# Mixer stage of a two-layer adaLN network: seven paired additions instead of five, and the softmax sums moved

### What is the reference?

```python
# 512 positions, 8 tokens each; 16 heads of 16 channels
q, k, v = split(h @ Wqkv.T + bqkv)              # [pos, head, token, 16]
Xc, Yc = q.T - mean(q), k.T - mean(k)           # mean over the 8 tokens
c = einsum('bhiT,bhjT->bhij', Xc, Yc)
corr = clip(c / sqrt(sum(Xc*Xc) * sum(Yc*Yc)), 0, 1)
corr = softmax(corr, axis=-2)                   # over i
attn = einsum('bhtd,bhde->bhte', v, corr)
x = x + gate * (attn @ Wout.T + bout)
h = layernorm(x) * (1 + cb) + sb                # and the router's logits of h
```

### What does the change do?

Products 2 and 3, 5 and 6, and 11 and 12 of the correlations are paired; before, only 10 and 11 were. The pairs of the attention (18, 21, 24, 27, each with the next) stay. The adding tree of the softmax denominators, which used the front of `squares`, gets a buffer of its own, so that ScalarE's squaring of the next round's q and k no longer waits for it; its four additions move from place 17 to place 24, and the reciprocal from 18 to 26.

```diff
+        tree = r.sb("tree", [P, HEADS, HD // 2, HD])
...
-        PAIRED = (10, 18, 21, 24, 27)
+        PAIRED = (2, 5, 11, 18, 21, 24, 27)
...
                     act.wait_ge(qk_ok.sem, qk_ok.at(nxt))
-                    if s is not None:
-                        act.wait_ge(zs_ok.sem, zs_ok.at(s))
                     nc.scalar.activation(squares[:, :, :], qk[:, :, :], ACT.Square).then_inc(sq.sem, 1)
...
             def softmax_sums(s):
-                tree = squares[:, 0:4, :].rearrange("p t c -> p (t c)").rearrange("p (h i j) -> p h i j", h=HEADS, i=8)
-                V.tensor_tensor(tree, corr[:, :, 0:8, :], corr[:, :, 8:16, :], ALU.add).then_inc(zs_ok.sem, 1)
+                V.tensor_tensor(tree[:, :, :, :], corr[:, :, 0:8, :], corr[:, :, 8:16, :], ALU.add).then_inc(zs_ok.sem, 1)
...
-                own = [(12, lambda b: clip(b, 0)), (15, lambda b: clip(b, 1)), (17, softmax_sums), (18, softmax_inverse), (NPR + 1, attention)]
+                own = [(12, lambda b: clip(b, 0)), (15, lambda b: clip(b, 1)), (24, softmax_sums), (26, softmax_inverse), (NPR + 1, attention)]
```

### What did one profiled run look like?

One profiled execution on the slowest core, in us unless ns is written; L12 is line 12 of the kernel. 1 busy time (PEld: TensorE's weight loads), 2 busy tenths in 40 slices (PEclk: granted clock), 3 DMA queues, 4 the chain that ended last, 5 costly groups with the idle time before them and its releaser, 6 DMA issues. The chain is left out here.

```text
span 3018.3 us, 32977 instructions
## 1 busy us (share of the span) xinstructions
PE 2542.8 (84%) x11182; PEld 1680.9 (56%) x11182; DVE 2189.5 (73%) x2031; ACT 1426.8 (47%) x2171; POOL 1336.6 (44%) x792
## 2 busy tenths in 40 slices
PE   5488898989898876569999947898989756999998
PEld 2233443434343322359999943444444335999998
DVE  1079999999999999554444426797979846777775
ACT  1264645554555543236566521322222013888886
POOL 0045565565556566357677510000000005877875
PEclk7799999999999978869999978998989866999999
DMA  7534554545455554234444340000000004888885
GB/s 170 90 106 134 146 151 134 155 132 154 125 159 138 148 147 132 84 108 107 101 110 114 60 121 0 14 32 24 14 28 14 28 29 133 253 260 252 258 255 152
DMA packets 233731, 360.03 MB, mean 119 GB/s; under 512 B 26195, under 2 KB 141651, under 8 KB 233635
## 3 DMA queue, kind: packets, MB, share of 16 engines
q1 hardware_dynamic: 195074, 299.73, 35.0%
q0 software_dynamic: 38400, 59.09, 8.9%
q10 hardware_dynamic: 160, 0.07, 0.0%
HBM read 320.16 MB, written 47.05 MB: 122 GB/s over the span
## 5 line engine op out<-in xcount | busy, mean ns | idle before, releaser
L573 POOL TENSOR_TENSOR mam_w<-mam_w,mam_bc 128x1024 f32<-128x1024 f32 x256 | 602.0, 2352 | 607.9 <-DVE mam_wp L484 607.9
L490 DVE TENSOR_TENSOR_SCAN mam_w<-mam_dA,mam_wp 128x1024 f32<-128x1024 f32 x256 | 585.5, 2287 | 39.6 <-ACT mam_dA L382 10.0
L602 PE MATMUL mam_yacc<-mam_w,keep_ident 128*128 128x512 f32 x1024 | 515.9, 630 | 105.8 <-POOL mam_w L573 104.8
L1871 PE MATMUL mix_bank<-mix_prod,keep_ident 128*128 128x512 f32 x864 | 404.7, 627 | 71.9 <-DVE mix_prod L1739 31.3
L602 PEld LDWEIGHTS mam_yacc<-mam_w,keep_ident 128*128 128x128 f32 x1024 | 193.2, 198 | 383.9 <-issue 196.5
L382 ACT ACTIVATE mam_dA<-mam_delta,mam_a_neg 128x511 f32<-128x511 f32 x512 | 332.5, 711 | 140.9 <-DVE mam_w L490 137.0
L751 POOL TENSOR_SCALAR rt_tile_id<-keep_iota,rt_tile 128x72 fp32r<-128x72 f32 (+1 forms) x64 | 41.5, 664 | 753.0 <-DVE rt_tile L864 753.0
L484 DVE TENSOR_TENSOR mam_wp<-mam_du,mam_bc 128x1024 f32<-128x1024 f32 x256 | 331.4, 1294 | 19.8 <-issue 2.1
L1871 PEld LDWEIGHTS mix_bank<-mix_prod,keep_ident 128*128 128x128 f32 x864 | 171.4, 201 | 291.4 <-issue 216.9
L644 PE MATMUL mam_fb<-mam_xs,mam_w_conv 128*128 128x512 f32 x512 | 238.7, 592 | 3.5 <-ACT mam_raw L388 3.5
L1114 PE MATMUL ex_hp<-ex_xTs,ex_w1s 128*128 128x256 f32 x1872 | 232.1, 284 | 7.1 <-issue 4.9
(11 more groups left out here) (256 smaller groups left out, 3760.2 us busy)
## 6 DMA issues: line engine op xcount, KB each, us to landing
mam_bc<-s_bc SPq DMA_DIRECT2D x256, 512.0 KB, 4.8
ex_w<-in_w SPq DMA_DIRECT2D x94, 1024.0 KB, 5.8
s_h<-s_modrow SPq DMA_DIRECT2D x16, 512.0 KB, 22.0
ex_b<-in_b SPq DMA_DIRECT2D x47, 128.0 KB, 3.1
mam_x<-in_x SPq DMA_DIRECT2D x8, 512.0 KB
mam_xres<-in_x SPq DMA_DIRECT2D x8, 512.0 KB, 7.5
mam_rep<-s_modrow SPq DMA_DIRECT2D x8, 512.0 KB, 8.5
s_x<-mam_x SPq DMA_DIRECT2D x8, 512.0 KB, 5.8
```

The source lines that it names most:

```text
L490: nc.vector.tensor_tensor_scan(w[q % 4][:, :, :].rearrange("p m t -> p (m t)"), dA[q % 4][:, :, :].rearrange("p m t -> p (m t)"), wp[:, :, ...
L573: nc.gpsimd.tensor_tensor(w[q % 4][:, :, :], w[q % 4][:, :, :], cn, ALU.mult).then_inc(hc_ok.sem, 1)
L602: ins = nc.tensor.matmul(yacc[:, m, :], ident[:, :], w[q % 4][:, m, :], start=False, stop=(q % NS == NS - 1))
L1871: mm = nc.tensor.matmul(bank[:, b0 + i, :], ident[:, :], prod[n % 4][:, 512 * i:512 * (i + 1)], start=a, stop=z)
```

### How fast was the old version?

| what | value |
|---|---|
| time, median of 3 runs | 3029.17 us (3026.48 to 3031.01) |
| profiled execution: its own time, and span | 3020.14 us, 3018.3 us |
| busy share of the span: PE / DVE / ACT / POOL | 84% / 73% / 47% / 44% |
| 1986 to 2061 us (correlations, second round): PE / DVE busy | 69.58 / 60.38 us of 75 |
| 1905 to 1986 us (attention, first round): PE / DVE busy | 69.12 / 69.09 us of 81 |
| mean granted TensorE clock, whole span | 0.922 |

### Did it help?

About level: a run takes 0.33% more time than it did.

The changed kernel takes 3040.05 us (median of 7 runs, 3035.87 to 3042.58) against 3030.66 us for the kernel before (7 runs, 3026.03 to 3033.43): ratio 1.0033, 95% interval 1.0021 to 1.0045, slower by about 10 us. The profiled execution took 3039.71 us with a span of 3037.9 us and a mean granted clock of 0.916; before it was 3020.14 us, 3018.3 us and 0.922. Of the 19.6 us between the two spans, 5.6 lie ahead of the mixer's first product (it starts at 1850.5 us instead of 1844.9), in work that the change doesn't touch.

What follows compares the result with a forecast made beforehand. TensorE looked like the correlation half's limit, but at product 12 it already waits for VectorE, whose additions delay it. Terms +6 (product 12), -4 (first round) and +2 (new gaps) gave +4 us: 3033 us, in 3019 to 3043.

Steps and rivals of the forecast that it cites:

- a loss of over 0.2%: Whole kernel: the case that the change makes it slower by over 0.2%, chance 0.36.
- a time within 0.2%: Whole kernel: the case that its time stays within 0.2% of the kernel before, chance 0.36.
- VectorE's second extra addition puts off the sum of product 12, three rounds: Correlation halves, rounds two to four: product 12 waits for an addition, its sum comes 2.2 us later; +2 us each, +6.
- TensorE's lighter load in the first round: First correlation half, without output steps on VectorE: TensorE's 15 sums become 13, VectorE's additions give some back; about -4 us.
- new gaps, the sum of 11 and 12 behind them slow, three rounds: Gaps on TensorE in general: the next sum is slow, perhaps 1 us in some halves; about +2 us in all.
- new gaps, the start of the qkv product slow, three rounds: Covered only by the same general term: new gaps may cost 1 us in some halves, about +2 us in all.
- TensorE waits for VectorE behind the moved softmax sums, three rounds: Attention half, place 24: the moved sums fall into waits of VectorE for TensorE; no cost counted.
- the centring comes sooner, three rounds: Attention half: the centring waits for ScalarE's copies of the transposes, so it was not to come sooner; 0.
- the first fits into waits: Correlation halves, rounds two to four: VectorE's first extra addition fits into waits of 1.33 and 1.14 us around the output bias.
- shift the idle time rather than end it: Attention half: moving the softmax sums only moves TensorE's idle time, since the qkv product waits for the centring.
- the kernel would end faster: Near 3016 us if centring follows VectorE's order, up to 3 us earlier, and correlation halves gain; over 0.2% faster, chance 0.28.

### Why was the prediction right in direction and short in size?

The change made the kernel slower by about 10 us (3040.05 against 3030.66 us, ratio 1.0033). The prediction had said +4 us; the time lies inside its range of 3019 to 3043 us, which is wider than the change. To a loss of over 0.2% it had given a chance of 0.36, no more than to a time within 0.2%. So the direction is no strong hit, and the sum was short.

The main cause is TensorE's clock: the change opens idle gaps on TensorE right ahead of work for which everything else waits, and this work then runs wholly or in part at the lower clock. In the first attention half the qkv product, the matmuls that make the next round's q, k and v, stands behind 5.96 us without work instead of 1.61; its granted clock is 0.51 instead of 1.00, and its first four records take 3.75 us instead of 1.95. With nothing but matmuls of zeros added in two such gaps of a round the changed kernel takes 3024.87 us against 3025.87 us for the kernel before, timed beside it (ratio 0.9998): the loss is gone.

What each step of the prediction came to, read from one traced execution of each kernel, in us over all rounds:

| step | predicted | in the two traces |
|---|---|---|
| VectorE's second extra addition puts off the sum of product 12, three rounds | +6 | +6.9 |
| TensorE's lighter load in the first round | -4 | -4.6 |
| new gaps, the sum of 11 and 12 behind them slow, three rounds | in the +2 | +6.2 |
| new gaps, the start of the qkv product slow, three rounds | in the +2 | +6.6 |
| transposes behind the attention half slow, ahead of two rounds | not named | +3.0 |
| TensorE waits for VectorE behind the moved softmax sums, three rounds | 0 | +2.1 |
| the centring comes sooner, three rounds | 0 | -4.8 |

The start of the qkv product is taken up to the next sum, the transposes by the start of the sum of 11 and 12 (52.1 us in the two rounds with slow transposes, 50.6 in the third). The rows add up to 15.4 us; the traced rounds differ by 15.2, the kernels' medians by 9.4, so the sizes are those of two executions.

- Product 12 is where TensorE has caught up with VectorE, the prediction said; of two extra additions on VectorE the first fits into waits, the second delays product 12 by 2.2 us in each of three rounds. That is right. With the new pairs alone (3034.18 us, ratio 1.0018) the sum of 11 and 12 starts 50.7 us after the round's first product instead of 48.3; without the pair 5 and 6 it is back at 48.5 us, and the kernel at ratio 1.0001. With another 2.3 us of VectorE's work ahead of it left out of the changed kernel it starts at 48.5 us in a round with fast transposes, and the kernel takes 3021.19 us (ratio 0.9986).
- The first round was to gain about 4 us. Right: its correlation half, where VectorE has no output steps, went from 60.6 to 56.0 us.
- The centring (the subtraction of the mean over tokens, which the qkv product waits for) was said to wait for ScalarE's copies of the transposes, so that moving the softmax sums would shift the idle time rather than end it. For the kernel before that wait was misread: there the copies had ended 1.2 to 2.5 us before the centring started, which came in VectorE's own order. With the sums moved it starts 1.1, 2.4 and 1.3 us sooner after product 16 in the first three rounds, and only then waits up to 5.09 us for the copies. This is the way in which, as the prediction added, the kernel would end faster; the slow start of the qkv product took it back.
- The moved sums were to fall into waits of VectorE. In part: TensorE now waits 0.74 us for an addition of VectorE behind them, in each of three rounds.
- New gaps were to cost 1 us in some halves, +2 us in all: this is the term that was mis-sized. Moving the sums alone costs about 6 us (3032.77 us, ratio 1.0021), and filling the gap ahead of the qkv product with zeros takes all of it away (3024.43 us, ratio 0.9996). In the correlation half the sum of 11 and 12 takes 5.1 to 6.8 us instead of 3.70, 1.4 to 3.1 us more in each of three rounds. The prediction read that a sum behind a gap is slow, but not where the slow piece would stand. Before, the gap lay ahead of the sum of 18 and 19, which took 5.40 us inside the wait for the centring and cost nothing. Now that sum runs early and fast, and the slow piece is the start of the qkv product, on which VectorE and ScalarE wait.
- TensorE's saved work (eight sums of 3.45 us over four rounds) was worth something in the first round only. In the others the sums taken off became waits of TensorE: 3.22 us ahead of the sum of 5 and 6, and 3.2 to 3.8 us ahead of that of 11 and 12, where it had been 0.37.

Both parts alone give 1.0018 and 1.0021; together they would give 1.0039, and the whole change gives 1.0033, the same within the intervals.

Two things stay open. One is how much of what the zeros gave back had been the change's own loss: in two rounds of that run's trace the sum of product 15 was fast too (3.68 us instead of 6.65 and 5.35, 4.6 us together), which had been slow before the change, and the kernel before was not run with zeros. For the moved sums alone this doubt is smaller, since with zeros the same sum took 5.2 to 5.3 us there, far from the full clock's 3.7. The other is why the transposes behind the attention half run at the lower clock in some rounds once the sums are moved (3.50 to 3.63 us instead of 1.94 to 1.97, granted clock 0.53 and 0.54 in the changed kernel, 1.00 before): the wait ahead of them is as long as before, and no run changed it alone. With the gap ahead of the qkv product filled they were fast in the first three rounds.

### What carries over to other kernels?

Where work is taken off an engine that has already caught up with its supplier, look for the gap that it leaves, and price the first piece behind the gap at the lower clock as well as at the full one. A slow start costs nothing inside another wait; a reordering that removes such a wait can push the slow start onto work that everyone waits for. To tell the clock from the delay, fill the gap with work that changes nothing (zeros added to an open sum) and see whether the loss goes; fill the gaps of the kernel before too, which was not done here, since zeros can also speed up work that was slow already.

### What did the hardware show unexpectedly?

- Matmuls of zeros kept the clock up: the sum of 11 and 12 behind 2.74 us of zeros had a granted clock of 1.00 in rounds three and four, where the changed kernel had 0.68 and 0.53.

```profile
2190.10:2193.70 3.60, 3.52 (x8) 1.58 (x9) 3.60 (x3) 1.34 (x1) 0.00 (x0) 1.00 0.89 288
2346.50:2350.10 3.60, 3.52 (x8) 1.58 (x9) 3.60 (x3) 1.34 (x1) 0.00 (x0) 1.00 1.00 295
```

- Gaps of the same length do not cost the same. With the pairs alone the sum of 5 and 6 stands behind 3.22 us of idle time in three rounds and took 5.33, 3.70 and 5.22 us, at a granted clock of 0.69, 1.00 and 0.70:

```profile
2014.92 5.33 PE L1871 MATMUL mix_bank<-mix_prod,keep_ident 128*128 128x512 f32 x8 [3.22 <-DVE mix_prod L1742]
...
2173.19 3.70 PE L1871 MATMUL mix_bank<-mix_prod,keep_ident 128*128 128x512 f32 x8 [3.22 <-DVE mix_prod L1742]
...
2332.58 5.22 PE L1871 MATMUL mix_bank<-mix_prod,keep_ident 128*128 128x512 f32 x8 [3.22 <-DVE mix_prod L1742]
```
